# First layer's routed experts: grouped weight loads, two-row token packets, a split held for one operand only, and an unrolled loop

## The chip, the cores and the metric

One Trainium2 chip, one of its cores. TensorE does matrix products, VectorE and ScalarE elementwise work, GpSimd some elementwise work and the indirect transfers, SyncE issues the other transfers, and 16 DMA engines carry all of them between DRAM and the core's own memory. The metric is the time of one execution on the device, in microseconds.

## The reference

Two decoder layers over 16 sequences of 64 tokens of width 256. The part that matters is the feed-forward of the first layer, for T = 1024 tokens and 32 experts of hidden width 128, four experts a token. An expert has room for 256 tokens (C).

```python
H, I, E, K = 256, 128, 32, 4
def _moe_core(x, gate_w, w13, w2):
    T = x.shape[0]
    N = T * K
    C = 2 * N // E
    ...
    buf = jnp.zeros((E, C, x.shape[1]), x.dtype).at[sorted_eid, pos].set(x[tok], mode='drop')
    gu = jnp.einsum('ech,ehf->ecf', buf, w13)
    g, u = jnp.split(gu, 2, axis=-1)
    act = jax.nn.silu(g) * u
    eo = jnp.einsum('eci,eih->ech', act, w2)
    out_slots = eo[sorted_eid, pos]
    routed = jnp.zeros_like(x).at[tok].add(out_slots * flat_w[order][:, None])
    return routed
shared = jax.nn.silu(x @ shared_gate_w) * (x @ shared_up_w) @ shared_down_w
out = residual + (routed + shared).reshape(B, S, Hd)
```

Before it come self attention and cross attention of the first layer; behind it causal attention, grouped cross attention and a dense mixture of the second layer.

## The kernel before

The function `moe_slots` holds the first layer's feed-forward, in two stages, each a block of five engine programs with a barrier between blocks.

**Routing.** The tokens are normalised, the four experts of each are found, and each token gets a slot number. GpSimd writes the token rows to their slots in DRAM (`slots_in`, 32 experts of CAP = 256 slots, 1 KB a row) by 32 indirect transfers, half of them issued in this block. In this stage the shared expert's weights and those of experts 0 and 1 are loaded and split: a float32 weight, scaled by 64, becomes a float16 high part and a float16 low part, since the products for gate and up are done in three float16 passes (`PASSES`: high by high, low by high, high by low).

**Experts.** First the second half of the indirect transfers is issued, while TensorE, ScalarE and VectorE do the shared expert; some steps of the sine tables for a later stage (`rope.angles`, `rope.rounded`, `rope.reduced`) stand in VectorE's program there. When all 32 transfers have landed (`scattered`), the loop over the 32 experts begins. For expert k:

- SyncE: `load_x` (256 KB of tokens into one of two buffers `xg`), `load_g` (gate and up weights, 256 KB, two buffers `rg`), `load_d` (down weights, 128 KB, two buffers `rd`), `store` (256 KB of results from `yo`). In period k it issues `load_x(k+3)`, `load_g(k+3)`, `load_d(k+2)`, `store(k-1)`, each behind its own wait and all in one queue. Tokens and results go as rows of 256 values, 1 KB each.
- TensorE: `hidden(k)`, 12 float16 products of 256 columns; `turn(k+2)`, 4 float32 transposes of the tokens of expert k+2; `down(k-1)`, 6 float16 products.
- ScalarE: `silu(k)`, `x_high(k+2)`, `a_high(k)` (high part of the activations), `y_out(k-1)` (result out of PSUM).
- VectorE: `times_up(k)`; `high_g(k+2)`, two passes over the gate and up weights (high part, and the scaled float32 in place); `x_low(k+2)`; `a_low(k)`; `high_d(k+1)`, two passes over the down weights.
- GpSimd: `low_g(k+2)` and `low_d(k+1)`, the low parts of both weights.

A dynamic loop (`Fori`) runs 26 of the 32 periods; three at either end are written out. Behind the loop stand `rope.shifted` on VectorE, `rope.sines` on ScalarE and, once all stores have landed, the first indirect fetch of result rows on GpSimd. PSUM buffers `p_x`, `p_h`, `p_y` are double, by the parity of k. The order of each engine's work is the order in which the code is written, and semaphores tie the engines together.

## Time and profile before

| | |
|---|---|
| median of 3 runs | 1099.77 us (1099.46 to 1103.67) |
| the profiled execution | 1104.6 us, its span 1102.8 us |
| TensorE busy | 845.6 us, 77% |
| VectorE busy | 722.0 us, 65% |
| ScalarE busy | 486.8 us, 44% |
| GpSimd busy | 384.1 us, 35% |
| second block of `moe_slots` | 242.8 to about 391.5 us |
| expert loop, first token load issued to last result out of PSUM | 270.15 to 383.41 us |

The times of single steps below are from the profiled execution, and places in it are microseconds from the start of its span.

### The profile page before, as it was taken

The numbers are of one execution on the slowest core, as the hardware profiler recorded it, in microseconds if no ns is written. First come the engines' busy times: TensorE is split into PE (matmuls) and PEld (weight loads), VectorE is DVE, ScalarE is ACT, GpSimd is POOL, SyncE is SP. The second block draws the span as 40 slices with busy tenths as digits, with TensorE's granted clock in tenths as the row PEclk, the third lists the DMA queues.
The fourth block names the chain that finished last, engine by engine and source line by source line (L and its number), as shares of the span: only waits on it lengthen the run. The fifth ranks groups of instructions, "written<-read, shape, count | busy, mean of one in ns | idle before, by whom it ended". The sixth has DMA issues, their size and how long they took to land. (4 is left out here: it accounts for less than half of the span.)

```text
span 1102.8 us, 17200 instructions
## 1 busy us (share of the span) xinstructions
PE 845.6 (77%) x5527; PEld 555.5 (50%) x5534; DVE 722.0 (65%) x1519; ACT 486.8 (44%) x1241; POOL 384.1 (35%) x348
## 2 busy tenths in 40 slices
PE   3995884343877716886788899888747999999997
PEld 2774663221666514663466667666633444444443
DVE  2772795654899916864778887776264655665565
ACT  0762441311555414552456555555343445454543
POOL 1110475366455465331544444343011121212120
PEclk9995897556999958996899999999857999999999
DMA  9900000222788621100000000000015443434441
GB/s 319 400 1 1 1 2 3 61 79 88 245 280 270 221 69 46 40 1 0 1 1 1 1 0 0 0 1 1 1 46 135 113 130 103 133 103 130 112 107 39
DMA packets 49346, 90.64 MB, mean 82 GB/s; under 512 B 7046, under 2 KB 30089, under 8 KB 48778
## 3 DMA queue, kind: packets, MB, share of 16 engines
q1 hardware_dynamic: 46218, 81.63, 23.8%
q0 software_dynamic: 3072, 8.30, 2.4%
q8 instruction: 31, 0.51, 0.2%
q14 instruction: 25, 0.20, 0.1%
HBM read 67.71 MB, written 22.29 MB: 82 GB/s over the span
## 5 line engine op out<-in xcount | busy, mean ns | idle before, releaser
L1182 POOL TENSOR_TENSOR m1ws<-m1raw,m1ws 128x768 f16<-128x768 f32 x33 | 55.0, 1668 | 219.1 <-ACT m1raw L1185 219.1
L716 POOL TENSOR_TENSOR xqr<-xqr,xt 128x512 f32<-128x512 f32 x48 | 61.2, 1275 | 140.0 <-DVE xt L1052 140.0
L1492 DVE TENSOR_TENSOR m1sg<-m1sg,m1Wb 128x512 f32<-128x512 f32 x66 | 62.2, 943 | 62.5 <-ACT m1sg L1410 52.0
L1452 PE MATMUL m1pg<-m1hs,m1ws 128*128 128x512 f16 x396 | 97.5, 383 | 3.9 <-PEq L58 3.9
L1463 PE MATMUL m1py<-m1ap,m1ws 128*128 128x512 f16 x396 | 96.3, 379 | 1.4 <-DVE m1ap L1504 1.4
L1452 PE MATMUL m1pu<-m1hs,m1ws 128*128 128x512 f16 x396 | 96.8, 381 | 0.0
L1414 ACT ACTIVATE m1ap<-m1ac 128x512 f16<-128x512 f32 x66 | 41.6, 630 | 117.2 <-DVE m1ac L1498 117.2
L1504 DVE TENSOR_TENSOR m1ap<-m1ac,m1ap 128x512 f16<-128x512 f32 x66 | 45.7, 692 | 45.9 <-ACT m1ap L1414 45.9
L1452 PEld LDWEIGHTS m1pg<-m1hs,m1ws 128*128 128x128 f16 x396 | 38.9, 98 | 51.4 <-issue 5.4
L1463 PEld LDWEIGHTS m1py<-m1ap,m1ws 128*128 128x128 f16 x396 | 38.6, 98 | 48.6 <-DVE m1ap L1504 2.3
L1452 PEld LDWEIGHTS m1pu<-m1hs,m1ws 128*128 128x128 f16 x396 | 39.0, 98 | 47.5 <-issue 1.4
L771 ACT ACTIVATE xsq<-xpr 128x512 f32<-128x512 f32 x48 | 28.8, 600 | 73.5 <-PE xpr L879 73.5
L916 PE MATMUL xpo<-xwo,xOT 128*128 128x256 f32 x256 | 59.6, 380 | 0.7 <-ACT xOT L791 0.7
L879 PE MATMUL xpr<-xparts,xhs 128*128 128x512 f16 x192 | 49.8, 399 | 7.8 <-DVE xkv L1032 5.2
L781 ACT ACTIVATE xE<-xps,xnb 128x128 f32<-128x128 f32 x128 | 45.4, 379 | 23.5 <-DVE xnb L1073 23.5
L1048 DVE TENSOR_REDUCE xss<-xsq 128x4 f32<-128x512 f32 x48 | 32.8, 682 | 34.9 <-ACT xsq L771 34.5
L916 PEld LDWEIGHTS xpo<-xwo,xOT 128*128 128x128 f32 x256 | 47.1, 190 | 7.2 <-ACT xOT L791 1.1
L879 PE MATMUL xpr<-xparts,xkv 128*128 128x512 f16 x192 | 46.5, 379 | 3.5 <-DVE xt L1052 3.5
L2009 PE MATMUL m0ph<-m0xs,m0wg 128*128 128x256 f16 x384 | 48.5, 277 | 0.6 <-DVE m0xs L2057 0.6
L1595 POOL TENSOR_TENSOR m0wg<-m0rg,m0wg 128x512 f16<-128x512 f32 x32 | 36.9, 1154 | 32.6 <-DVE m0rg L2046 32.6
L1498 DVE SCALAR_TENSOR_TENSOR m1ac<-m1pu,m1sg 128x512 f32<-128x512 f32 x66 | 45.7, 692 | 2.5
L1410 ACT ACTIVATE m1sg<-m1pg 128x512 f32<-128x512 f32 x66 | 39.3, 596 | 16.8 <-PE m1pg L1452 16.8
(315 smaller groups left out, 2056.5 us busy)
## 6 DMA issues: line engine op xcount, KB each, us to landing
m1Wb<-wt_dram SPq DMA_DIRECT2D x66, 256.0 KB, 3.9
m1raw<-in_m_w SPq DMA_DIRECT2D x33, 384.0 KB, 4.2
slots_in<-zeros SPq DMA_DIRECT2D x1, 8192.0 KB, 26.7
m0rg<-in_m_wgu SPq DMA_DIRECT2D x32, 256.0 KB, 3.7
m0xg<-slots_in SPq DMA_DIRECT2D x32, 256.0 KB, 3.7
slots_out<-m0yo SPq DMA_DIRECT2D x32, 256.0 KB, 2.8
m0rd<-in_m_wd SPq DMA_DIRECT2D x32, 128.0 KB, 3.1
xwo<-in_x_wo SPq DMA_DIRECT2D x1, 2048.0 KB, 18.6
```

Source lines behind the costliest of these rows:

```text
L716: pool.tensor_tensor(blk, blk, t2[:, k % 2, :, :], ALU.add).then_inc(add_ok, 1)
L781: ins = act.activation(E[:, c, :], p_s[k % 2][:, i, :], ACT.Exp, bias=nb[:, c:c + 1], scale=XSCALE, accum_out=sm[:, c:c + 1])
L879: ins = pe.matmul(p_r[k % 2][:, :, :].rearrange("p h d -> p (h d)"), lhs, rhs, start=(i == 0), stop=(i == 5))
L916: ins = pe.matmul(p_o[u][:, 0:D], OT[:, h, :, :].rearrange("p b q -> p (b q)"), wo[:, h, :], start=(h == 0), stop=(h == XH - 1))
L1182: pool.tensor_tensor(ws[:, u, 1, :], raw[:, u, :], ws[:, u, 0, :], ALU.subtract).then_inc(prep_ok, 1)
L1414: act.activation(ap[:, q, 0, :], ac[:, q, :], ACT.Copy).then_inc(ah_ok, 1)
L1452: ins = pe.matmul(bank[:, :], part(ws, u, sw, c, which), hs[:, sh, c, CH * q:CH * q + CH], start=(k == 0), stop=(k == 5))
L1463: ins = pe.matmul(p_y[c][q][:, :], ws[:, u, sw, GU + P * c:GU + P * c + P], ap[:, q, sa, :], start=(first and k == 0), stop=(last and k == ...
L1492: dve.tensor_tensor(sg[:, q, :], sg[:, q, :], Wb[:, u, CH * q:CH * q + CH], ALU.mult).then_inc(sw_ok, 1)
L1498: dve.scalar_tensor_tensor(ac[:, q, :], p_u[q][:, :], 1.0 / (H_UP * W_UP), sg[:, q, :], ALU.mult, ALU.mult).then_inc(act_ok, 1)
L1504: dve.tensor_tensor(ap[:, q, 1, :], ac[:, q, :], ap[:, q, 0, :], ALU.subtract).then_inc(al_ok, 1)
L2009: ins = pe.matmul(p_h[u][:, which, :], wg[:, u, sw, P * (2 * c + which):P * (2 * c + which) + P], xs[:, u, sx, c, :], start=(i == 0), stop ...
```

## The change

- The weights lie in DRAM so that one transfer brings two experts' gate and up weights (`m0_wgu`, 512 KB, 4 KB a partition) or four experts' down weights (`m0_wd`, 512 KB, 4 KB a partition). There are three buffers of the first kind (`NG`) and two of the second (`ND`), all five filled during routing, behind `rope.load`.
- A partition holds two neighbouring slots instead of slots 128 apart, so that a token or result transfer moves 2 KB a partition. Four token buffers (`NX`) instead of two.
- The down product is done in float32, straight from the loaded weights `rd` and the activations `ac`: `high_d`, `low_d`, `a_high`, `a_low` and their tiles are gone, and `down` has 2 products instead of 6.
- The gate and up split is one step on ScalarE (`g_high`) and one on VectorE (`g_low`, with the scaling inside); GpSimd does nothing in the loop. For experts 0 and 1 it is done at the start of the second block instead of in routing.
- The loop is written out for all 32 experts.
- `rope.rounded`, `rope.reduced` and `rope.shifted` stand inside the expert loop, behind experts 4, 8, 11, 14, 17, 20 and 23.

```diff
-        rg = m.sb("m0rg", [P, 2, GU])
-        rd = m.sb("m0rd", [P, 2, D])
+        NG, ND, NX = 3, 2, 4
+        rg = m.sb("m0rg", [P, NG, 2, GU])
+        rd = m.sb("m0rd", [P, ND, 4, D])
         wg = m.sb("m0wg", [P, 2, 2, GU], F16)
-        wd = m.sb("m0wd", [P, 2, 2, D], F16)
...
+        def load_g(sp, j):
+
+            if j >= NG:
+                sp.wait_ge(gl_ok, 2 * (j - NG + 1))
+            sp.dma_start(rg[:, j % NG, :, :], a["m0_wgu"][j, :, :, :]).then_inc(gin[j % NG], 16)
+
+        def load_d(sp, j):
+
+            if j >= ND:
+                sp.wait_ge(y_ok, 4 * (j - ND + 1))
+            sp.dma_start(rd[:, j % ND, :, :], a["m0_wd"][j, :, :, :]).then_inc(din[j % ND], 16)
...
-                    load_g(sp, 0, 0)
-                    load_g(sp, 1, 1)
-                    load_d(sp, 0, 0)
-                    load_d(sp, 1, 1)
                     rope.load(sp)
+                    for j in range(NG):
+                        load_g(sp, j)
+                    for j in range(ND):
+                        load_d(sp, j)
...
-                    low_g(pool, 0, 0)
-                    low_g(pool, 1, 1)
-                    low_d(pool, 0, 0)
...
+            def slots_of(dram, k):
+
+                return dram[k * CAP:k * CAP + CAP, :].rearrange("(p s) d -> p s d", s=ST)
...
+                    def load_x(k):
+                        if k >= NX:
+                            sp.wait_ge(xt_ok, k - NX + 1)
+                        sp.dma_start(xg[:, k % NX, :, :], slots_of(slots_in, k)).then_inc(xin[k % NX], 16)
+
+                    def store(k):
                         sp.wait_ge(yo_ok, k + 1)
...
+                    for k in range(NX):
+                        load_x(k)
+                    for k in range(E0):
+                        if k >= 1 and k + NX - 1 < E0:
+                            load_x(k + NX - 1)
+                        if k % 2 == 0 and k // 2 + NG < E0 // 2:
+                            load_g(sp, k // 2 + NG)
+                        if k % 4 == 0 and k > 0 and k // 4 + ND - 1 < E0 // 4:
+                            load_d(sp, k // 4 + ND - 1)
+                        if k >= 1:
+                            store(k - 1)
+                    store(E0 - 1)
...
+                    def g_high(k):
+                        act.wait_ge(gin[k // 2 % NG], 16 * (k // 2 // NG) + 16)
+                        act.activation(wg[:, k % 2, 0, :], rg[:, k // 2 % NG, k % 2, :], ACT.Copy, scale=W_UP).then_inc(gh_ok, 1)
...
+                    for k in range(E0):
+                        silu(k)
+                        if k + 2 < E0:
+                            g_high(k + 2)
+                            x_high(k + 2)
+                        if k >= 1:
+                            y_out(k - 1)
...
+                    def down(k):
+                        u = k % 2
+                        pe.wait_ge(act_ok, k + 1)
+                        pe.wait_ge(din[k // 4 % ND], 16 * (k // 4 // ND) + 16)
...
                         for s in range(ST):
-                            for i, (sw, sa) in enumerate(PASSES):
-                                ins = pe.matmul(p_y[u][:, s, :], ap[:, u, sa, P * s:P * s + P], wd[:, u, sw, :],
-                                                start=(i == 0), stop=(i == 2))
+                            ins = pe.matmul(p_y[u][:, s, :], ac[:, u, P * s:P * s + P], rd[:, k // 4 % ND, k % 4, :], start=True, stop=True)
                         ins.then_inc(y_ok, 1)
...
+                    def g_low(k):
+                        dve.wait_ge(gh_ok, k + 1)
+                        dve.scalar_tensor_tensor(wg[:, k % 2, 1, :], rg[:, k // 2 % NG, k % 2, :], W_UP, wg[:, k % 2, 0, :],
+                                                 ALU.mult, ALU.subtract).then_inc(gl_ok, 1)
...
                         if q == 1:
-                            rope.rounded(dve)
+                            g_low(0)
+                            g_low(1)
...
+                    for k in range(E0):
+                        times_up(k)
+                        if k + 2 < E0:
+                            g_low(k + 2)
+                            x_low(k + 2)
+                        if k == 4:
+                            rope.rounded(dve)
+                        if k in (8, 11, 14):
+                            rope.reduced(dve, (8, 11, 14).index(k))
+                        if k in (17, 20, 23):
+                            rope.shifted(dve, (17, 20, 23).index(k))
```

VectorE before, one of the experts that are written out (`m0ac` is `times_up`, `m0wg` and `m0rg` are `high_g`, `m0xs` is `x_low`, `m0ap` is `a_low`, `m0wd` and `m0rd` are `high_d`):

```order
L2062 SCALAR_TENSOR_TENSOR m0ac<-m0ph,m0sg 128x256
L2045 TENSOR_SCALAR m0wg<-m0rg 128x512
L2046 TENSOR_SCALAR m0rg<-m0rg 128x512
L2057 SCALAR_TENSOR_TENSOR m0xs<-m0px,m0xs 128x512
L2067 TENSOR_TENSOR m0ap<-m0ac,m0ap 128x256
L2052 TENSOR_SCALAR m0wd<-m0rd 128x256
L2053 TENSOR_SCALAR m0rd<-m0rd 128x256
```

VectorE of the changed kernel at the same place, two experts and the first of the moved steps:

```order
L2015 SCALAR_TENSOR_TENSOR m0ac<-m0ph,m0sg 128x256
L2003 SCALAR_TENSOR_TENSOR m0wg<-m0rg,m0wg 128x512
L2008 SCALAR_TENSOR_TENSOR m0xs<-m0px,m0xs 128x512
L2015 SCALAR_TENSOR_TENSOR m0ac<-m0ph,m0sg 128x256
L2003 SCALAR_TENSOR_TENSOR m0wg<-m0rg,m0wg 128x512
L2008 SCALAR_TENSOR_TENSOR m0xs<-m0px,m0xs 128x512
L612 TENSOR_SCALAR turns<-turns 128x1536
L613 TENSOR_SCALAR turns<-turns 128x1536
```

Seven steps an expert became three, and the two steps of `rope.rounded` now stand behind expert 4.

SyncE's queue before, one written-out period and the start of the next:

```order
L1883 DMA m0xg<-slots_in 128x2x256
L1586 DMA m0rg<-in_m_wgu 128x512
L1591 DMA m0rd<-in_m_wd 128x256
L1887 DMA slots_out<-m0yo 128x2x256
L1883 DMA m0xg<-slots_in 128x2x256
```

SyncE's queue of the changed kernel, four periods from the load of expert 7's tokens on:

```order
L1857 DMA m0xg<-slots_in 128x512
L1587 DMA m0rg<-in_m_wgu 128x1024
L1593 DMA m0rd<-in_m_wd 128x1024
L1861 DMA slots_out<-m0yo 128x512
L1857 DMA m0xg<-slots_in 128x512
L1861 DMA slots_out<-m0yo 128x512
L1857 DMA m0xg<-slots_in 128x512
L1587 DMA m0rg<-in_m_wgu 128x1024
L1861 DMA slots_out<-m0yo 128x512
L1857 DMA m0xg<-slots_in 128x512
L1861 DMA slots_out<-m0yo 128x512
```

A token load still comes right behind the store of the period before; of the weight loads, one of each pair and three of each four are gone, and the ones left are larger.

## Rows read from the trace of the kernel before

**Rows 1.** The page's first part: busy time, share and instructions of each engine.

```profile
PE 845.6 (77%) x5527; PEld 555.5 (50%) x5534; DVE 722.0 (65%) x1519; ACT 486.8 (44%) x1241; POOL 384.1 (35%) x348
```

**Rows 2.** Windows: length, busy of PE, PEld, DVE, ACT, POOL; clock, DMA share, GB/s.

```profile
28.00:52.00 24.00, 22.43 (x249) 17.98 (x248) 17.95 (x47) 17.03 (x65) 3.83 (x6) 0.96 1.02 420
...
283.00:372.00 89.00, 70.41 (x587) 56.55 (x586) 85.61 (x189) 47.67 (x107) 48.81 (x54) 1.00 0.85 273
...
1097.00:1099.00 2.00, 0.59 (x6) 0.36 (x4) 1.40 (x4) 0.00 (x0) 0.00 (x0) 1.00 0.82 269
```

**Rows 3.** Timeline, VectorE, one expert: start, length, line, tile and shapes.

```profile
322.06 0.78 DVE L2045 TENSOR_SCALAR m0wg<-m0rg 128x512 f16<-128x512 f32 x1
322.76 0.41 DVE L2046 TENSOR_SCALAR m0rg<-m0rg 128x512 f32<-128x512 f32 x1
323.10 0.68 DVE L2057 SCALAR_TENSOR_TENSOR m0xs<-m0px,m0xs 128x512 f16<-128x512 f32 x1
323.70 0.99 DVE L2067 TENSOR_TENSOR m0ap<-m0ac,m0ap 128x256 f16<-128x256 f32 x1
...
325.02 0.41 DVE L2062 SCALAR_TENSOR_TENSOR m0ac<-m0ph,m0sg 128x256 f32<-128x256 f32 x1
325.35 0.78 DVE L2045 TENSOR_SCALAR m0wg<-m0rg 128x512 f16<-128x512 f32 x1
```

**Rows 4.** Timeline, TensorE, turn and down; in brackets the idle time before.

```profile
344.56 0.66 PE L1997 MATMUL m0px<-ident,m0xg 128*128 128x128 f32 x4 [0.42 <-DMA m0xg<-slots_in]
345.05 0.82 PE L2023 MATMUL m0py<-m0wd,m0ap 128*128 128x256 f16 x6
...
348.60 0.66 PE L1997 MATMUL m0px<-ident,m0xg 128*128 128x128 f32 x4 [1.42 <-DMA m0xg<-slots_in]
```

**Rows 5.** Timeline, ScalarE and then SyncE's queue at the same place.

```profile
346.05 0.59 ACT L1950 ACTIVATE m0yo<-m0py 128x512 f32<-128x512 f32 x1
...
344.40 0.38 SPq L1883 DMA_DIRECT2D m0xg<-slots_in  x1
...
346.81 0.41 SPq L1887 DMA_DIRECT2D slots_out<-m0yo  x1
347.77 0.38 SPq L1883 DMA_DIRECT2D m0xg<-slots_in  x1
```

**Rows 6.** The tile view of m0xg, its last line: the 32 token loads.

```profile
DMA to landing us min/median/max: 2.6/3.7/4.4
```

**Rows 7.** Timeline, TensorE: gate and up products of experts 0, 1, 31, then a down.

```profile
275.61 2.74 PE L2009 MATMUL m0ph<-m0xs,m0wg 128*128 128x256 f16 x12 [0.63 <-DVE m0xs L2057]
...
278.99 1.57 PE L2009 MATMUL m0ph<-m0xs,m0wg 128*128 128x256 f16 x12
...
378.63 1.47 PE L2009 MATMUL m0ph<-m0xs,m0wg 128*128 128x256 f16 x12
379.94 0.82 PE L2023 MATMUL m0py<-m0wd,m0ap 128*128 128x256 f16 x6
```

**Rows 8.** Timeline, TensorE, a later stage: float32 products of 256 columns, two records each.

```profile
792.36 7.17 PE L916 MATMUL xpo<-xwo,xOT 128*128 128x256 f32 x32 [0.69 <-ACT xOT L791]
```

**Rows 9.** Page, part 5: line, shapes, count, busy us, mean ns, idle before.

```profile
L1504 DVE TENSOR_TENSOR m1ap<-m1ac,m1ap 128x512 f16<-128x512 f32 x66 | 45.7, 692 | 45.9 <-ACT m1ap L1414 45.9
```

**Rows 10.** Timeline before the loop: GpSimd's indirect transfers, then VectorE beside them.

```profile
260.33 2.25 POOL L1603 DMA_INDIRECT slots_in<-m0h,slot  x1 [0.30 <-issue]
262.89 1.49 POOL L1603 DMA_INDIRECT slots_in<-m0h,slot  x1 [0.30 <-issue]
...
266.48 0.97 POOL L1603 DMA_INDIRECT slots_in<-m0h,slot  x1 [0.30 <-issue]
...
261.78 3.55 DVE L618 SCALAR_TENSOR_TENSOR red<-turns,red 128x1536 f32<-128x1536 f32 x2
```

**Rows 11.** Timeline behind the loop: last result out of PSUM, first fetch.

```profile
382.81 0.60 ACT L1950 ACTIVATE m0yo<-m0py 128x512 f32<-128x512 f32 x1 [0.90 <-PE m0py L2023]
...
386.50 1.06 POOL L1548 DMA_INDIRECT rows<-slots_out,slot  x1 [5.79 <-DMA slots_out<-m0yo]
```

More of the change, by code:

```diff
@@ L1842, in moe_slots @@
         with e.stack:
[L1843 removed]
+            xg = e.sb("m0xg", [P, NX, ST, D])
             xs = e.sb("m0xs", [P, 2, 2, DC, CAP], F16)
@@ L2028, in _ @@
-                    turn(1, 1)
-                    def period(k, u):
-                        hidden(k, u)
-                        if has(k + 2):
-                            turn(k + 2, u)
-                        if has(k - 1):
-                            down(k - 1, 1 - u)
-                    periods(pe, period)
-                    down(E0 - 1, 1)
+                    turn(0)
+                    turn(1)
+                    for k in range(E0):
+                        hidden(k)
+                        if k + 2 < E0:
+                            turn(k + 2)
+                        if k >= 1:
+                            down(k - 1)
@@ L2081, in _ @@
                                                  ALU.mult, ALU.add).then_inc(sx_ok, 1)
-                    for i in range(3):
-                        rope.reduced(dve, i)
-                    x_low(0, 0)
-                    x_low(1, 1)
-                    def period(k, u):
-                        times_up(k, u)
-                        if has(k + 2):
-                            high_g(k + 2, u)
-                            x_low(k + 2, u)
-                        a_low(k, u)
-                        if has(k + 1):
-                            high_d(k + 1, 1 - u)
-                    periods(dve, period)
-                    for i in range(3):
-                        rope.shifted(dve, i)
+                    x_low(0)
+                    x_low(1)
+                    for k in range(E0):
+                        times_up(k)
+                        if k + 2 < E0:
+                            g_low(k + 2)
[6 more added lines that the diff above has]
+                            rope.shifted(dve, (17, 20, 23).index(k))
                     dve.wait_ge(sx_ok, NT)
```

178 lines of the change are left out of this document (48 added, 130 removed).

## Prediction

> **What bounds the kernel now.** I read the busy line first, then the windows of the expert loop, then one expert of it on each engine, then the wait that TensorE shows there, and last the work ahead of the loop and behind it. TensorE is busy most over the whole span [rows 1], but an average says little of this stage: from 283 to 372 us VectorE is busy 85.61 of 89 us, TensorE 70.41, ScalarE 47.67, GpSimd 48.81, and the DMA engines 0.85 of the time at 273 GB/s [rows 2].
>
> One expert on VectorE starts its steps at 322.06, 322.76, 323.10 and so on, with no idle time noted, and the same step comes again at 325.35 [rows 3]. So the period is 3.29 us and VectorE fills it. Of it 0.92 us goes to the step of L2067, 256 columns, whose record is 0.99 us long, while L2062 with as many columns takes 0.41. Over the whole loop, expert 0's products start at 275.61 and expert 31's at 378.63 [rows 7]: 103.0 us for 31 steps, 3.32 each.
>
> TensorE waits in this loop too, 0.42 and 1.42 us before two neighbouring turns, each time for the token load [rows 4]. That wait costs nothing while VectorE is the bound, but it shows a second loop that is nearly as long. Follow it: turn starts at 344.56, down at 345.05 (0.50 later), the copy out of PSUM at 346.05 (1.00) for 0.59, the store is issued at 346.81 (0.17 after its end), the next token load at 347.77 (0.96; the other half of the periods have 0.62, mean 0.79) [rows 4, 5]. The load issued at 344.40 let the turn at 348.60 start, 4.2 us later; the landing is 3.7 us in the median, 2.6 at least, 4.4 at most [rows 6]. This loop spans two experts. With landing L, twice the period is 0.50 + 1.00 + 0.59 + 0.17 + 0.79 + L = 3.05 + L. The measured 3.3 asks L = 3.5, near the median. So the two loops close almost together, and removing the VectorE work alone frees little: the token loop is next.
>
> **What the change does to each engine, per expert.**
>
> VectorE keeps times_up (0.33 from start to start), x_low (0.60) [rows 3] and gets g_low, 512 columns from two operands: nearest is L1504, 0.69 us [rows 9]. At most 1.7 us. The moved table steps are 1.8 us at the largest (3.55 for two [rows 10]) and come in seven of 32 periods, beside more than 1.2 us that VectorE then has free in each; the work that they delay is needed a period later. I cost them at nothing. With less free time they would cost up to 0.6 us each, 4 us in all.
>
> ScalarE loses a_high and gets g_high, 512 columns, as large as y_out's 0.59 us [rows 5]. With silu and x_high it comes to about 2.2 us, not the bound. GpSimd has nothing left.
>
> TensorE: hidden stays, 1.31 us from its start to the next group (378.63 to 379.94 [rows 7]); turn 0.50 [rows 4]; down becomes two float32 products of 256 columns. A later stage does 16 of those (two records each) in 7.17 us [rows 8], 0.45 each, so 0.90 where six float16 products now end in 0.82. The floor of TensorE is 1.31 + 0.50 + 0.90 = 2.71 us.
>
> DMA: 896 KB an expert as before, but in 352 pieces instead of 768. At today's 273 / 0.85 = 321 GB/s for a full queue that is 2.86 us. A stretch with mostly 4 KB pieces ran at 420 GB/s with the share at 1.02; small stores at the end ran at 269 with 0.82, 328 for a full queue [rows 2]. Between these bounds, 2.2 and 2.9 us. DMA is below or just above TensorE's floor, not far over it.
>
> The Trainium skill (DMA: Bandwidth & Descriptors, Where 436 GB/s comes from) says that transfers between DRAM and a core's own memory are held to about 358 GB/s; the 420 GB/s in [rows 2] speak against that as a ceiling. By the page an expert's 917,504 bytes would take 2.56 us, still under TensorE's floor.
>
> **The token loop afterwards.** The code still puts load_x(k+3) behind store(k-2) in the one queue, four buffers or not: the buffers would allow it earlier, the order does not. So this loop remains. Its parts: turn 0.50; down to the copy 0.90 plus the same lag of 0.18 plus the end of the last product, 1.21 in all; copy 0.59; 0.17; store to load 0.50, since no loop registers are computed (an estimate: the issue takes 0.38 to 0.41 [rows 5]); sum 2.97. Twice the period is 2.97 + L.
>
> L is the unknown. Bound below: 2.6, the least one measured. Above: 3.7, today's median, if larger pieces bring nothing, since 512 KB weight loads now stand in the same queue. Against that, three in four periods have no load_d and every second no load_g, so most token loads queue only behind their store. I take the middle, 3.15. Period (2.97 + 3.15) / 2 = 3.06 us; with 2.6 it is 2.79, with 3.7 it is 3.34.
>
> The Trainium skill (DMA: Bandwidth & Descriptors, Anatomy of one DMA) gives 2.0 us plus bytes over 436 GB/s for one DMA of the GpSimd path. That is 2.60 for 256 KB, and the least landing in [rows 6] agrees. If every load kept to it, the sum below would end near 1080 us.
>
> **The sum, against the profiled execution's 1104.6 us.**
> - Loop. First interval 3.38 us, at TensorE's lower clock, kept [rows 7]. The next three on preloaded tokens at TensorE's floor, 8.1. Then 26 at 3.06, 79.6. The last without a turn 2.2. Together 93.3 instead of 103.0: 9.7 us less.
> - Ahead of the loop. The loop waits for the last indirect transfer. Three of these take 2.25, 1.49 and 1.49 us (two of the latter) where undisturbed ones take 0.97, just while VectorE does rope.reduced [rows 10]; with it moved, 1.28 + 0.52 + 0.52 = 2.3 us less. TensorE, ScalarE and VectorE wait there anyway, so all of it is gained. The two g_low steps take the place of rope.rounded, which disturbs too: I set these against each other, with up to 1.3 us, the worst of the three, either way.
> - Routing. Six steps less on ScalarE and three on GpSimd, beside VectorE's work; 0.1 us or so, left out. The larger preloads are issued at the start of routing and first read in the second block; nothing for them.
> - End. Between silu and down a_high and a_low fall out (about 0.9 us), down gets longer by 0.2 to 0.4: 0.5 us less. The moved rope.shifted frees nothing, since the first fetch on GpSimd waits for the last store, 386.50 against a copy that starts at 382.81 [rows 11].
>
> Sum 12.5 us: 1092.1 for the profiled execution. That one was 4.8 us above the median of the runs; a saving in one stage is the same in both, so 1099.8 - 12.5 = 1087.3 us.
>
> The Trainium skill (GPSIMD Engine Reference, Specifications) says that GpSimd shares its interface with VectorE when that runs an instruction with two inputs from the core's memory or in a two-port mode. The slow transfers in [rows 10] agree. By this rule g_low(0) and g_low(1), with two such inputs, slow them again: up to 1.3 of the 2.3 us would come back, and the time would be 1088.6.
>
> **The rivals.**
> - *The token load lands fast and TensorE is the bound.* L at 2.6 gives 26 x 0.27 = 7.0 us more, 1080.3; TensorE's floor gives 8.8 to 9.1 us more, 1078.4. For it: half of the DMA pieces are gone. Against: stores and loads still meet in each period, and the least landing is rare now.
> - *The larger pieces bring nothing, or don't become larger on the chip.* L stays at 3.7, the period is 3.34, and the loop gives only 9.7 - 7.3 = 2.4 us. With the head and the end 5.2 us: 1094.6. For it: at 0.85 the queue is loaded today, and 512 KB in one piece of queue delays what follows by up to 1.6 us.
> - *Slower: the token loads queue behind the weights.* If the queue never empties at 321 GB/s, a token load stands behind its store (0.8 us) and on average 384 KB of weights (1.2 us). With the least landing that is 4.6 us, the period 3.79, and the loop 26 x 0.73 = 19.0 us longer than forecast: 1106.3. It turns to a loss where the mean landing passes 4.1 us (26 / 2 x 0.96 = 12.5). Against: 2.86 us of transfer in a period of over 3 leaves gaps, so the queue does empty.
> - *The code written out is fetched too slowly*, or some cost of that kind that no row shows. From 28 to 52 us written-out code ran beside a DMA share of 1.02, with TensorE busy 22.43 of 24 us [rows 2]. It would take 0.5 us an expert to spoil the gain, 1100 or over.
>
> **How the numbers follow.** Forecast, landing of 2.9 to 3.45 us, times 1084 to 1092: 0.45. Fast landing or TensorE's floor, 1078 to 1084: 0.27. Landing as today or more, 1092 to 1099: 0.19, of which 0.07 is still below 1094.3. Queueing behind weights and slower: 0.05. Code or unseen costs: 0.04. What a measurement can tell from no change is about 0.5%, 5.5 us. So faster 0.79, same 0.15, slower 0.06. The range of 8 in 10 leaves out the floor's last step and the slower cases: 1079 to 1097.
>
> **What would show it.** VectorE's busy share in the loop falls to about 0.55 and no step waits for it. TensorE's turn still waits for m0xg in most periods, by some 0.35 us; if it doesn't, the period is near 2.7 and the first rival is right. The landing of m0xg near 3.15 and the time from store to token load near 0.5 are the two terms to read. The last indirect transfer ahead of the loop starts 2.3 us earlier. The forecast is wrong if another wait stands before hidden or down: for m0wg, m0rd, or for y_out, which also waits for the store of two experts before.

## The result, and the profile after

The changed kernel takes 1097.78 us in the median of 17 runs (1093.66 to 1101.40), the kernel before 1101.54 us beside it (17 runs). The ratio is 0.9968, 95% interval 0.9955 to 0.9980: some 3.5 us less, where 12.5 were forecast. 1097.78 lies 10.5 us above the forecast of 1087.3 and 0.8 us above the end of its range.

The profiled execution has a span of 1096.0 us, that of before 1102.8. It splits at three places that can be read on both sides. Expert 0's products start 3.85 us earlier (275.61 to 271.76 us), expert 31's only 1.61 us earlier (378.63 to 377.02), and the first fetch on GpSimd 2.42 us earlier (386.50 to 384.08) [rows 7, 11]. So the part ahead of the loop gave 3.85 us, **the loop took back 2.24**, and the end gave 0.81. The other 4.4 us of the two spans' difference lie behind the first fetch, in stages that the change doesn't touch. From the first fetch to the end it is 716.3 us in the one profile of before, and 710.4 to 713.8 us in those of the changed kernel and of the fourteen experiments, whose code is the same there. So this part varies by itself by over 3 us, and nothing is built on it.

The page's first line, then the window over the loop (length, busy of PE, PEld, DVE, ACT, POOL; clock, DMA share, GB/s), to be held against [rows 1, 2]:

```profile
PE 844.8 (77%) x5463; PEld 555.5 (51%) x5470; DVE 678.4 (62%) x1397; ACT 490.4 (45%) x1235; POOL 323.1 (29%) x284
```

```profile
283.00:372.00 89.00, 72.16 (x504) 59.12 (x503) 53.56 (x83) 50.14 (x101) 0.00 (x0) 0.96 0.75 253
```

VectorE fell from 85.61 to 53.56 of 89 us and GpSimd from 48.81 to nothing: the work is gone as it should. TensorE's busy time hardly rose, the DMA share fell to 0.75, and the granted clock is no longer 1.00. No engine is the bound by its busy time. The waits of TensorE in that window, and the tile view of m0xg over the whole run (who waited, then the landing):

```profile
PE m0px L1959 <- DMA m0xg<-slots_in: 16.8, 9, 3.0
```

```profile
  PE m0px L1959: 29.6, 11
...
DMA to landing us min/median/max: 2.6/3.8/5.9
```

TensorE waits for tokens 16.8 us, in nine waits of up to 3.0. The largest landing rose from 4.4 [rows 6] to 5.9 us. Where nothing is late the loop runs as hoped, faster than the floor of 2.71 that I worked out: expert 3's products start 2.62 us behind expert 2's. Timeline of TensorE there:

```profile
276.72 1.47 PE L1972 MATMUL m0ph<-m0xs,m0wg 128*128 128x256 f16 x12
278.03 0.60 PE L1959 MATMUL m0px<-ident,m0xg 128*128 128x128 f32 x4
278.47 1.03 PE L1986 MATMUL m0py<-m0rd,m0ac 128*128 128x256 f32 x4
279.34 1.47 PE L1972 MATMUL m0ph<-m0xs,m0wg 128*128 128x256 f16 x12
```

One long wait, first on TensorE, then on SyncE's queue, then the landing of the one load issued at 344.14:

```profile
341.58 0.66 PE L1959 MATMUL m0px<-ident,m0xg 128*128 128x128 f32 x4 [0.46 <-DMA m0xg<-slots_in]
...
344.26 0.60 PE L1959 MATMUL m0px<-ident,m0xg 128*128 128x128 f32 x4
...
350.04 0.66 PE L1959 MATMUL m0px<-ident,m0xg 128*128 128x128 f32 x4 [3.01 <-DMA m0xg<-slots_in]
```

```profile
341.32 0.45 SPq L1587 DMA_DIRECT2D m0rg<-in_m_wgu  x1
343.14 0.33 SPq L1593 DMA_DIRECT2D m0rd<-in_m_wd  x1
343.77 0.33 SPq L1861 DMA_DIRECT2D slots_out<-m0yo  x1
344.14 0.43 SPq L1857 DMA_DIRECT2D m0xg<-slots_in  x1
```

```profile
DMA to landing us min/median/max: 5.9/5.9/5.9
```

The token load stands behind two weight loads of 512 KB, issued in the 2.8 us ahead of it, and a store of 256 KB. While it is under way the DMA engines are never free, a share of 1.00 in the window that holds it:

```profile
344.20:350.00 5.80, 2.83 (x23) 2.24 (x20) 3.81 (x6) 2.80 (x6) 0.00 (x0) 1.00 1.00 296
```

Read one by one, the loads of experts 12, 16, 20, 24 and 28 landed after 5.9, 5.6, 5.9, 5.9 and 5.8 us: every fourth, the one behind load_g and load_d in one period. Those of experts 14, 18, 22, 26 and 30, which lie two experts further, took 2.8 to 3.3 us. The turns that wait over 2 us are those of experts 12, 16, 20, 24 and 28.

### The profile page after: what moved, and what is told of

Same layout as the page of the kernel before. It is cut to its first block and busy times, and to the rows that moved or that the text cites. A ratio compares the mean times of both kernels' runs of the same rounds, so it can differ in the third digit from the quotient of the medians.

```text
span 1096.0 us, 16150 instructions
## 1 busy us (share of the span) xinstructions
PE 844.8 (77%) x5463; PEld 555.5 (51%) x5470; DVE 678.4 (62%) x1397; ACT 490.4 (45%) x1235; POOL 323.1 (29%) x284
## 5 line engine op out<-in xcount | busy, mean ns | idle before, releaser
L1548 POOL DMA_INDIRECT rows<-slots_out,slot x32 | 33.0, 1031 | 128.3 <-DMA slots_out<-m0yo 119.0
```

## The experiments

In the tables of this section the **period** is the start of turn(31) less that of turn(5), over 26; the **mean landing** is over the token loads from expert 7 or 8 on, each read by itself (which of the two it is matters by less than 0.1 us); the **chain** is c plus that landing, over the number of periods between the store that releases a token load and its turn. c runs from a turn to the issue of the next token load of its chain; for the changed kernel it is read here as 324.34 - 321.79 = 2.55 us. Timeline of TensorE, ScalarE and SyncE's queue:

```profile
321.79 0.66 PE L1959 MATMUL m0px<-ident,m0xg 128*128 128x128 f32 x4 [2.46 <-DMA m0xg<-slots_in]
...
322.29 1.03 PE L1986 MATMUL m0py<-m0rd,m0ac 128*128 128x256 f32 x4
...
323.35 0.60 ACT L1906 ACTIVATE m0yo<-m0py 128x512 f32<-128x512 f32 x1 [0.27 <-PE m0py L1986]
...
323.98 0.32 SPq L1861 DMA_DIRECT2D slots_out<-m0yo  x1
324.34 0.43 SPq L1857 DMA_DIRECT2D m0xg<-slots_in  x1
```

| kernel | us, median (runs) | ratio to before, 95% | mean landing | chain | period | clock 283 to 360 |
|---|---|---|---|---|---|---|
| before | 1101.54 (17) | 1 | 3.54 | 3.30 | 3.35 | 1.00 |
| changed | 1097.78 (17) | 0.9968 (0.9955 to 0.9980) | 3.90 | 3.23 | 3.51 | 0.98 |
| e1 token load earlier | 1078.13 (4) | 0.9819 (0.9793 to 0.9845) | 4.62 | 2.39 | 2.85 | 1.00 |
| e4 no weights | 1081.52 (4) | 0.9843 (0.9812 to 0.9873) | 2.97 | 2.76 | 2.84 | 1.00 |
| e2 cut by partitions | 1095.15 (10) | 0.9968 (0.9949 to 0.9987) | 4.31 | 3.43 | 3.45 | 1.00 |
| e7 expert by expert | 1091.02 (9) | 0.9920 (0.9895 to 0.9945) | 3.80 | 3.18 | 3.23 | 1.00 |
| e11 down weights only so | 1088.61 (6) | 0.9914 (0.9890 to 0.9938) | 3.68 | 3.12 | 3.21 | 1.00 |
| e13 down load a period later | 1089.52 (6) | 0.9907 (0.9885 to 0.9930) | 3.78 | 3.17 | 3.20 | 1.00 |
| e6 1 KB token rows | 1100.68 (10) | 1.0011 (0.9988 to 1.0033) | 4.08 | 3.32 | 3.81 | 0.93 |
| e3 weights on ScalarE's queue | 1110.98 (4) | 1.0105 (1.0071 to 1.0139) | 4.53 | 3.54 | 4.05 | 0.91 |
| e8 tables ahead again | 1100.62 (10) | 1.0004 (0.9975 to 1.0032) | 3.93 | 3.24 | 3.65 | 0.91 |

(For before, c is the prediction's 3.05.) Every run stands against runs of the kernel before on the same chip.

**e1_x_early.** The four token buffers allow the next load one place earlier than the order does.

```diff
-                        if k >= 1 and k + NX - 1 < E0:
-                            load_x(k + NX - 1)
+                        if k + NX < E0:
+                            load_x(k + NX)
```

> The changed kernel with each token load issued one period earlier: load_x(k+4) instead of load_x(k+3) stands ahead of the store in period k, which its four buffers allow. Theory A (a token load lands late when it stands behind 512 KB weight loads in the one queue, and it is issued too late to bear that): the longest wait of a turn in the changed kernel is 3.0 us and the load now gets about 2.6 us more, so nearly all of the 18 us of waits inside the loop go, and the loop's 31 steps fall from 105 to 81 to 87 us: 1077 to 1083 us. Theory B (the DMA engines can't carry more than the 253 GB/s that they do in the loop): the period stays near 3.4 us, 1095 to 1098 us.

Measured: 1078.13 us, by the ratios 0.0149 x 1100 = 16 us under the changed kernel (20 by the medians, which are of different chips). Its window over most of the loop, and two of its waits there:

```profile
283.00:360.00 77.00, 70.97 (x528) 60.38 (x525) 54.17 (x86) 50.92 (x106) 0.00 (x0) 1.00 0.84 291
```

```profile
ACT m0yo L1906 <- DMA slots_out<-m0yo: 8.4, 6, 2.5
...
PE m0px L1959 <- DMA m0xg<-slots_in: 5.0, 5, 1.9
```

The landings got longer (mean 4.62, up to 7.1) and yet TensorE's waits fell to 5.0 us, since the chain now has three periods. It alone would allow 2.39 us; TensorE needs 2.62, and with the waits that are left the period came down to 2.85. The loop's 31 steps take 86.8 us, 268.71 to 355.47, in the upper part of what theory A gave. So it is the token load's lead that the changed kernel lacks.

**e4_no_weights.** load_g and load_d are left out of the loop; experts from 6 (gate, up) and 8 (down) on work with weights that are already there.

```diff
-                        if k % 2 == 0 and k // 2 + NG < E0 // 2:
-                            load_g(sp, k // 2 + NG)
-                        if k % 4 == 0 and k > 0 and k // 4 + ND - 1 < E0 // 4:
-                            load_d(sp, k // 4 + ND - 1)
...
+                        if k // 2 < NG:
                             act.wait_ge(gin[k // 2 % NG], 16 * (k // 2 // NG) + 16)
...
+                        if k // 4 < ND:
                             pe.wait_ge(din[k // 4 % ND], 16 * (k // 4 // ND) + 16)
```

> The changed kernel without any weight load inside the loop: experts from 6 on use the gate and up weights, from 8 on the down weights, that already lie in the buffers. The token traffic and the order are unchanged. Theory A: landing of the token loads at most 3.3 us, no turn waits 1 us, period 2.65 to 2.85, 1076 to 1084 us. If waits of some 0.4 us stand before most turns, the token loop itself (store, then load) has a part of its own beside the weights, 1084 us or over. Theory B predicts the same as A here, since the bytes fall by a third.

Measured: 1081.52 us. The window, and the landing:

```profile
283.00:360.00 77.00, 73.41 (x539) 60.98 (x539) 56.32 (x88) 52.71 (x108) 0.00 (x0) 1.00 0.55 181
```

```profile
DMA to landing us min/median/max: 2.6/2.8/4.4
```

With the weights gone the landing falls to 2.8 in the median: the weights are what token loads queue behind. And still this kernel, with 384 of an expert's 896 KB left out, is not faster than e1 with all of them. The short chain costs 0.2 us a period (2.84 against 2.62) even with the queue little more than half used. The time and the period came as expected, but not each step: the tokens of experts 12 and 17 landed after 3.9 and 4.0 us, where at most 3.3 was expected, and their turns waited 1.0 and 1.1 us. What held them up isn't known.

**e2_pieces.** The same 4 KB packets, but each 512 KB load cut by partitions: 64 at a time for the gate and up weights, 32 for the down weights, one piece of each per period.

```diff
-            sp.dma_start(rg[:, j % NG, :, :], a["m0_wgu"][j, :, :, :]).then_inc(gin[j % NG], 16)
+            for q in range(2) if piece is None else (piece,):
+                sp.dma_start(rg[64 * q:64 * q + 64, j % NG, :, :], a["m0_wgu"][j, 64 * q:64 * q + 64, :, :]).then_inc(gin[j % NG], 16)
...
-                        if k % 2 == 0 and k // 2 + NG < E0 // 2:
-                            load_g(sp, k // 2 + NG)
+                        if k // 2 + NG < E0 // 2:
+                            load_g(sp, k // 2 + NG, k % 2)
```

> The changed kernel with its weight loads cut by partitions: 512 KB of gate and up weights in two pieces of 64 partitions, 512 KB of down weights in four of 32, one piece of each a period, still 4 KB in one packet. Order and time of the token loads unchanged. Theory A (queueing behind the large loads): the worst landing of a token load falls from 5.9 to about 4 us and the stall of up to 3 us in every fourth period goes, 1084 to 1090 us, at the cost of more issues on SyncE. Theory B (total DMA rate): same bytes, same rate, 1096 to 1099 us.

Measured: 1095.15 us, not told apart from the changed kernel. The window, and the same one of the changed kernel:

```profile
283.00:360.00 77.00, 61.27 (x441) 49.36 (x440) 48.97 (x74) 44.93 (x88) 0.00 (x0) 1.00 0.90 259
...
283.00:360.00 77.00, 63.06 (x449) 51.68 (x448) 49.05 (x75) 44.78 (x90) 0.00 (x0) 0.98 0.79 263
```

The DMA engines are busier (0.90) and move no more: 259 / 0.90 = 288 GB/s for a full queue, against 263 / 0.79 = 333 in the changed kernel. The two chains are alike now (the mean landing is 4.42 us for even experts and 4.32 for odd ones, and the chain fits, 3.43 and 3.45), but landings are longer, up to 6.3 us where about 4 was expected. So this run neither confirms nor refutes that lumps cost; it changed the rate too.

**e7_single_loads.** The loads cut by experts instead: one expert's gate and up weights (2 KB a partition) and one expert's down weights (1 KB) in each period, over all 128 partitions.

```diff
+                sp.dma_start(rg[:, j % NG, q, :], a["m0_wgu"][j, :, q, :]).then_inc(gin[j % NG], 16)
...
+                sp.dma_start(rd[:, j % ND, q, :], a["m0_wd"][j, :, q, :]).then_inc(din[j % ND], 16)
```

> The changed kernel with the weights fetched one expert at a time, in every period, in 2 KB pieces (gate and up) and 1 KB pieces (down) over all 128 partitions, as before the change, into the same buffers and no later than now. If the lumps of 512 KB cost more than the larger pieces bring, it is faster than the changed kernel, 1088 to 1094 us. If what counts is the mean amount that stands ahead of a token load, it is the same, 1095 to 1099 us, as it was with weight loads cut by partitions.

Measured: 1091.02 us, some 5 us under the changed kernel by the ratios (0.0048 x 1100), give or take 3. Smaller packets, more of them, and faster.

**e6_rows_1k.** Token and result transfers as before, slots 128 apart, 1 KB pieces.

```diff
-                return dram[k * CAP:k * CAP + CAP, :].rearrange("(p s) d -> p s d", s=ST)
+                return dram[k * CAP:k * CAP + CAP, :].rearrange("(s p) d -> p s d", p=P)
```

> The changed kernel with the old placement of slots: a partition holds slots 128 apart, so token and result transfers move 1 KB pieces again; all else as changed. If the size of the pieces sets the rate of the queue, as the theory of queueing needs, landings grow and the loop gets 3 to 10 us longer: 1100 to 1108 us. If the pieces don't matter, 1096 to 1099 us.

Measured: 1100.68 us, by the ratios 4.7 us over the changed kernel. So the 2 KB token rows do gain, on the transfers that are waited for, while the larger weight loads cost. Not all of it need be the landings: the clock was lower here, too (0.93).

**e3_act_queue.** Weight loads issued by ScalarE, behind y_out, in its own queue.

```diff
                         if k >= 1:
                             y_out(k - 1)
+                        if k % 2 == 0 and k // 2 + NG < E0 // 2:
+                            load_g(act, k // 2 + NG)
+                        if k % 4 == 0 and k > 0 and k // 4 + ND - 1 < E0 // 4:
+                            load_d(act, k // 4 + ND - 1)
```

> The changed kernel with the weight loads of the loop issued by ScalarE behind y_out, so that they go through its queue and no longer stand ahead of token loads in SyncE's. Theory A: a token load shares the engines with a weight load instead of waiting for all of it, worst landing 4 to 5 us, half of the waits go, 1085 to 1092 us. Theory B: no change, 1096 to 1099 us. If the issue of a transfer by ScalarE costs it 0.5 us or more in its order, y_out and the store get later and it can be slower than 1099 us.

Measured: 1110.98 us, the slowest of all. Landings of up to 7.4 us, waits of up to 4.6. The window:

```profile
283.00:360.00 77.00, 57.50 (x374) 45.83 (x372) 42.42 (x64) 37.56 (x76) 0.00 (x0) 0.91 0.68 228
```

A second queue gave no way round: a token load that is issued after the weights still lands late. Why it is worse than one queue isn't settled, since the issues also moved to another place in time.

**e8_tables_ahead.** rope.rounded and rope.reduced stand ahead of the loop again, the rest is as changed.

```diff
-                        if k == 4:
-                            rope.rounded(dve)
-                        if k in (8, 11, 14):
-                            rope.reduced(dve, (8, 11, 14).index(k))
...
+                    rope.rounded(dve)
+                    for i in range(3):
+                        rope.reduced(dve, i)
                     x_low(0)
```

> The changed kernel with rope.rounded and rope.reduced back ahead of the expert loop, beside the last indirect transfers. If moving them is what made the loop begin 3.85 us earlier, by letting GpSimd issue its transfers undisturbed, the loop begins 2.3 to 3.9 us later and the time is 1100 to 1102 us. If the earlier begin comes from elsewhere, 1097 to 1098 us.

Measured: 1100.62 us, by the ratios 4.0 us over the changed kernel; the two intervals, 0.9975 to 1.0032 and 0.9955 to 0.9980, overlap a little. GpSimd's first and last indirect transfer and two slow ones between (the one at 258.43 stands beside rope.rounded alone), here, then the same in the changed kernel with the transfer beside g_low(0) and g_low(1):

```profile
241.85 2.68 POOL L1597 DMA_INDIRECT slots_in<-m0h,slot  x1 [3.65 <-POOLq L58]
...
258.43 1.89 POOL L1597 DMA_INDIRECT slots_in<-m0h,slot  x1 [0.30 <-issue]
260.62 2.22 POOL L1597 DMA_INDIRECT slots_in<-m0h,slot  x1 [0.31 <-issue]
...
266.72 0.97 POOL L1597 DMA_INDIRECT slots_in<-m0h,slot  x1 [0.30 <-issue]
```

```profile
243.12 2.67 POOL L1597 DMA_INDIRECT slots_in<-m0h,slot  x1 [3.65 <-POOLq L58]
...
249.92 1.14 POOL L1597 DMA_INDIRECT slots_in<-m0h,slot  x1 [0.30 <-issue]
...
264.16 0.97 POOL L1597 DMA_INDIRECT slots_in<-m0h,slot  x1 [0.30 <-issue]
```

```profile
249.53 1.29 DVE L2003 SCALAR_TENSOR_TENSOR m0wg<-m0rg,m0wg 128x512 f16<-128x512 f32 x2
```

From the first to the last transfer it is 24.87 us here and 21.04 in the changed kernel: 3.83 us. That is what moving the steps is worth ahead of the loop. (Expert 0's products start only 2.76 us later here, 274.52 against 271.76, since this execution's first transfer started 1.27 us earlier.) The time doesn't show it as cleanly. Its difference of 4.0 us is known to some 3 us only, and in the profile the loop was slower too, 3.65 us a period against 3.51, at a clock of 0.91.

**e11_single_d.** Only the down weights expert by expert; the gate and up loads stay at 512 KB.

```diff
-                        if k % 4 == 0 and k > 0 and k // 4 + ND - 1 < E0 // 4:
-                            load_d(sp, k // 4 + ND - 1)
+                        if k >= 4 and k // 4 + ND - 1 < E0 // 4:
+                            load_d(sp, k // 4 + ND - 1, k % 4)
```

> The changed kernel with only the down-projection's weights loaded expert by expert (128 KB each period); the gate and up weights stay in 512 KB loads every second period. In the changed kernel the longest landings of the tokens stood behind a gate-and-up load and a down load in a row, 1 MB, every fourth period. If it is this pair that costs, breaking it up gives most of e7's 6.8 us: 1091 to 1093 us. If every 512 KB load costs alike, a third of them is gone and some 2 us with them: 1095 to 1097. If the number of loads on the queue costs (24 more issues of about 0.4 us each on the Sync engine): slower than 1098.

Measured: 1088.61 us. The ratio, 0.9914, is not told apart from e7's 0.9920: breaking up the down load alone gives e7's gain. That the 512 KB gate and up loads do no harm by themselves is shown to within some 3 us only.

**e13_d_odd.** Nothing cut: the 512 KB down load is issued one period later, in a period without a gate and up load.

```diff
-                        if k % 4 == 0 and k > 0 and k // 4 + ND - 1 < E0 // 4:
+                        if k % 4 == 1 and k > 1 and k // 4 + ND - 1 < E0 // 4:
```

> The changed kernel with each 512 KB down-projection load issued one period later, at k = 5, 9, 13 and so on, so that it never follows a gate-and-up load in the same period. Bytes, sizes and number of loads are as in the changed kernel. Two chains of token loads alternate, one of even and one of odd experts; in the changed kernel every landing of 5.9 us fell into the same chain, with 2.8 or 2.9 between: (2 x 2.55 + 5.9 + 2.9) / 4 = 3.48 us a period, measured 3.51. If it is this chain that sets the loop, landings of about 4.4 and 3.7 in the one and 4.5 and 2.8 in the other give 3.30, and 26 x 0.2 = 5 us less: 1092 to 1093 us. If only the mean landing counts, nothing changes: 1098. If a down load is late where it is issued a period later, TensorE waits for m0rd and it is slower: over 1099.

Measured: 1089.52 us, 0.0061 x 1100 = 6.7 us under the changed kernel, with the same bytes, sizes and number of loads. The mean landing fell only from 3.90 to 3.78, worth 26 x 0.06 = 1.6 us; even and odd experts' tokens now land after 3.81 and 3.83 us, where it was 4.26 and 3.64. The chain alone gave 5 us, which lies within the noise of the 6.7. A second thing changed with it: no wait was over 1.7 us and the clock stayed at 1.00. By the changed kernel's mean clock of 0.96 over 89 us, up to 0.04 x 89 = 3.6 us of the gain can be the clock's (an estimate); the times don't separate the two.

**e9_early_single.** e1 and e7 together.

> The token load one place earlier (as in e1) and the weights expert by expert (as in e7) together. Alone they took the time from the changed kernel's 1098 us to 1078 and 1091, 20 and 7 us. If both act through one thing, the token load that lands after TensorE's turn is due, they don't add: with the earlier load TensorE waited for tokens only 5.0 us in the 77 us that were looked at, so the single loads can give back that at most, 1073 to 1078 us. If the 512 KB loads cost something of their own, for example by holding up the stores, the gains add: about 1071 us. If the smaller packets cost more than the lumps once the lead is there, it is slower than e1: 1080 to 1083.

Measured: 1074.72 us (5 runs), ratio 0.9782 (0.9760 to 0.9804), the least median of all, 24 us under the kernel before. Its window, then turn(5) and turn(31) on the timeline:

```profile
283.00:340.00 57.00, 57.00 (x437) 49.87 (x436) 47.57 (x74) 41.56 (x88) 0.00 (x0) 1.00 1.00 350
```

```profile
280.99 0.60 PE L1961 MATMUL m0px<-ident,m0xg 128*128 128x128 f32 x4
...
349.02 0.60 PE L1961 MATMUL m0px<-ident,m0xg 128*128 128x128 f32 x4
```

68.03 us for 26 experts, 2.617 each: TensorE never idles from 283 to 340 us, and the DMA engines are full too, at 350 GB/s. Times don't tell whether the two gains add: by the ratios 16.4 and 5.3 us alone, 20.5 together, each within some 3. The trace does: TensorE's only wait for tokens is the one ahead of the loop, so both act through the one wait, and it is used up. Against e1 alone (0.9819) the intervals overlap; the trace of e1 has 5.0 us of that wait left, this one none, and the period fell from 2.85 to 2.62.

**e5_early_yo3, e10_early_single_yo3, e14_x_early5, e12_store_first.** Four tries for more, around e1 and e9. The first two have a third result buffer, the third a fifth token buffer and one more place of lead (its code is e1's with one number changed), the last the store ahead of the weight loads.

```diff
-            yo = e.sb("m0yo", [P, 2, ST, D])
+            yo = e.sb("m0yo", [P, NY, ST, D])
...
-        NG, ND, NX = 3, 2, 4
+        NG, ND, NX = 3, 2, 5
...
                         if k + NX < E0:
                             load_x(k + NX)
+                        if k >= 1:
+                            store(k - 1)
```

> Token loads one period earlier, as in the run of that name, and three result buffers yo instead of two. With the earlier loads alone, y_out waited 8.4 us in six places (2.5 us at most) for the store of two experts before, since that store now stands behind a token load and the weights. If these waits are on the path, up to 8 us more come off: 1070 to 1076 us. If the queue is simply full in those places, the wait moves on to a token load or to the weights and the time stays at 1077 to 1080 us.

> As e9, with a third result buffer. In e5 the third buffer took the waits of ScalarE for its store away and the time stayed at 1077.8 against 1078.1. Lead theory: the same again, within 1 us of e9. If the store is what is late once the tokens are in time: 2 to 4 us under e9.

> Five token buffers and the token load issued two places earlier than in the changed kernel (one earlier than in e1); the weights stay in 512 KB loads. The chain then has four periods for 2.55 us and the landing: at TensorE's 2.61 us a period that leaves 7.9 us for a landing, and the longest in e1 was 7.1. So no wait for tokens remains and the loop is 26 x (2.745 - 2.61) = 3.5 us shorter than in e1: 1074 to 1075, as e9. If the deeper queue only makes each landing longer, because loads stand behind more stores and weights, TensorE waits as long as in e1: 1078.

> As e9, with the store of the result issued ahead of that period's weight loads and behind the token load. The store no longer stands behind weights, so ScalarE's waits for its buffer (8.4 us in e1) go; the weights come one store later, with 3 and 2 groups of buffers as cover. Lead theory: within 1 us of e9, since the next token load is issued at the same place behind the same store. If stores are what is late: 2 to 4 us under e9, as e10. If the weights get late: TensorE or ScalarE waits for m0rg or m0rd appear and it is slower than e9.

Measured: e5 1077.76 us (4 runs, 0.9803, 0.9771 to 0.9836), e10 1076.22 (5, 0.9781, 0.9759 to 0.9803), e14 1078.42 (5, 0.9798, 0.9774 to 0.9823). None is told apart from e1 or e9: once the tokens are in time, more buffers bring nothing that these runs can tell. In e14 tokens are waited for twice, 0.8 us in all, but its landings grew to 5.42 in the mean from expert 8 on, and those of the stores from 3.83 in e1 to 4.14. Its time is the second one of its expectation, though not by that way, and its period is 2.84, as e1's. (The 2.745 in the expectation was counted from turn(6); from turn(5) e1 has 2.85.) The wait of ScalarE for a store that it shows from 283 to 360 us:

```profile
ACT m0yo L1906 <- DMA slots_out<-m0yo: 15.6, 10, 3.7
```

The queue's length moved the wait from one transfer to another. e12 took 1084.85 (4, 0.9862, 0.9837 to 0.9886), 9 us over e9, and shows the third case of its expectation. SyncE's queue, the landing of that load, and TensorE's weight load for the down product:

```profile
293.46 0.46 SPq L1595 DMA_DIRECT2D m0rd<-in_m_wd  x1
```

```profile
DMA to landing us min/median/max: 4.6/4.6/4.6
```

```profile
298.08 0.73 PEld L1988 LDWEIGHTS m0py<-m0rd,m0ac 128*128 128x128 f32 x4 [2.46 <-DVE m0ac L2017]
```

The wait is put down to VectorE, which had long been done; the load issued at 293.46 landed at 293.46 + 4.6 = 298.06, and TensorE went on at 298.08. The last quarter of a group of down weights came too late, since one semaphore stands for the group of four.

## Why the prediction was wrong

The direction was right, and ahead of the loop and behind it the gain was there and larger than forecast. The loop was wrong: it was to give 9.7 us and took 2.24. That the time ended only 0.8 us above the range is luck in part, since other terms erred the other way. Stage by stage:

- **The views and the second loop: right.** VectorE's work went and the token loop was next, with the turn waiting for m0xg. Its formula, with the c that was measured and the mean landing, holds where landings are even: in before, e2, e4, e7, e11 and e13 it is within 0.09 us of the measured period.
- **The constant of that loop, 2.97: 0.42 too large.** It is 2.55. From the store to the load it is 0.36 where I put 0.50, and down to the copy and copy to store came out shorter too. This term erred against the change, 26 / 2 x 0.42 = 5.5 us.
- **The step that failed is the landing L.** I took 3.15, the middle between the least, 2.6, and today's median, 3.7, which I held for the bounds. The mean is 3.90, outside them and longer than the 3.54 of before: 26 / 2 x 0.75 = 9.8 us. The argument for the middle was that three in four periods have no load_d and every second no load_g. That counts loads by number, but a load that comes half as often is twice as large: the bytes ahead of the token loads are the same. By that the mean should have stayed; why it rose is not settled. Even the spread loads of e7 land after 3.80. Not shown, but at hand: a token load now follows its store after 0.36 us, where it was 0.79, and so meets more of it in the queue.
- **A mean was the wrong thing to put in, too.** Turns alternate between two chains, of even and of odd experts, and TensorE takes them in turn, so the slower chain sets the pace of both. The double load falls on every fourth expert, always in one chain: (2 x 2.55 + 5.9 + 2.9) / 4 = 3.48 us, measured 3.51, where the mean gives 3.23. That is 26 x 0.25 = 6.5 us more. The three terms make 9.8 + 6.5 - 5.5 = 10.8 us, and 26 x (3.51 - 3.06) = 11.7 is what these 26 periods ran over; the 0.9 us left fit the low clock of two stretches (see the last section). e13 evens the chains with the same bytes, sizes and number of loads, and gains.
- **The rival "larger pieces bring nothing", 1094.6,** came within 3.2 us of the time, but not by its reason: the token rows do bring something (e6), the weight loads take more.
- **The rival "the token loads queue behind the weights"** had the mechanism. It was dismissed with "the queue does empty". It does, with the DMA share at 0.75; but it is full for the one load in four that then sets the period. The kernel stayed on the winning side of its turning point, 4.1, but that is luck: the point assumes the constant of 2.97 and a mean landing, and both were off. The slower chain's landings have a mean of 4.26. What saved the gain is the shorter constant, and the 1.9 us more that came ahead of the loop and behind it.
- **Ahead of the loop: 2.3 forecast, 3.85 measured.** 0.41 is that the first transfer of the block starts earlier (243.53 to 243.12). That can be chance: in the experiments' traces it starts anywhere from 241.56 to 243.25. From there to the last one it is 24.22 us before and 21.04 after, 3.18 less; 0.26 lies behind the last one. Besides rope.reduced, rope.rounded had slowed transfers, and I had set the g_low steps against it as equal. The block's first transfer, the two beside rope.rounded and the last, on GpSimd's timeline of the kernel before:

```profile
243.53 2.65 POOL L1603 DMA_INDIRECT slots_in<-m0h,slot  x1 [3.68 <-POOLq L58]
...
250.32 1.61 POOL L1603 DMA_INDIRECT slots_in<-m0h,slot  x1 [0.30 <-issue]
252.23 1.41 POOL L1603 DMA_INDIRECT slots_in<-m0h,slot  x1 [0.30 <-issue]
...
267.75 0.97 POOL L1603 DMA_INDIRECT slots_in<-m0h,slot  x1 [0.30 <-issue]
```

  They lost 0.64 and 0.44 us. Not all of the 0.64 need be rope.rounded's, since a step on m0sap runs at 250.24, too; but in e8 the transfer at 258.43, beside rope.rounded alone, took 1.89. The one transfer beside g_low(0) and g_low(1) took 1.14 instead of 0.97 in the changed kernel. By the Trainium skill (GPSIMD Engine Reference, Specifications) GpSimd shares its interface with VectorE when that has two inputs from the core's memory. The traces agree, but by less than the 1.3 that I gave as the most: 0.17 us for these two steps in the changed kernel, and up to 0.5 in the experiments, where the transfer there took 1.05 to 1.48.
- **TensorE's floor, the cost of VectorE's moved steps, the code written out: right.** 2.62 instead of 2.71; e9 runs 26 experts in a row at 2.617 with the table steps among them and all code written out.
- **The end: 0.5 forecast, 0.81 measured.** Nothing hangs on it.

By the Trainium skill (DMA: Bandwidth & Descriptors, Anatomy of one DMA), whose formula is for the GpSimd path, one would estimate 2.60 us for a transfer of this size. The trace agrees where only a store is ahead of it: e4 has 2.6 at least and 2.8 in the median. With weight loads ahead a landing here took up to 5.9 us.

## What to carry to other kernels

Where a small load is waited for and large loads share its queue, ask for the landings of the worst chain, not for the mean over all. An estimate of the worst is the least landing plus what stands ahead in the queue: here 2.6 us and 1.25 MB at 333 GB/s, 6.5 us, where 5.9 was measured; part of it will have gone through by then. Larger but rarer loads make it worse at equal bytes when they fall together. Issuing the awaited load one place earlier was worth 16 us here and cost two lines; keeping two large loads out of the same period 7 us, by a changed remainder. When buffers are added, look whether the order of issue lets them be used: four token buffers were there, three were in use.

## What the runs showed of the hardware that was not expected

- **Clock.** After some of the long waits TensorE's products run slow. Before the products at 365.25 us the turn had waited 2.90 us; the timeline, then the window around them (the clock is the sixth number after the length):

```profile
363.86 0.66 PE L1959 MATMUL m0px<-ident,m0xg 128*128 128x128 f32 x4 [2.90 <-DMA m0xg<-slots_in]
...
365.25 2.77 PE L1972 MATMUL m0ph<-m0xs,m0wg 128*128 128x256 f16 x12
```

```profile
363.80:368.20 4.40, 4.34 (x22) 3.44 (x23) 0.69 (x1) 1.34 (x3) 0.00 (x0) 0.66 0.33 96
```

The granted clock is 0.66 there, so most of that stretch was at 1.2 GHz, and twelve products take 2.77 instead of 1.47 us. The length of the last wait doesn't decide it: the clock also fell behind the wait of 2.31 us at 306.72, and behind the longest, 3.01 us at 350.04, it stayed at 1.00. In the window from 283 to 360 us e13, with no wait over 1.7 us, kept 1.00; the changed kernel, with waits of up to 3.0, had 0.98; e3, with up to 3.9 there, had 0.91. The four kernels below 1.00 are also those whose period lies furthest above the chain's, if e1 is left aside, where TensorE's own 2.62 us is more than the chain. The traces show how much of that excess is the clock and how much the unevenness, when the slower chain is read by itself (means over the even experts from 8 to 30):

| kernel | c | landing | half of the sum | period |
|---|---|---|---|---|
| changed | 2.63 | 4.26 | 3.44 | 3.51 |
| e8 | 2.95 | 4.27 | 3.61 | 3.65 |
| e6 | 2.86 | 4.48 | 3.67 | 3.81 |
| e3 | 2.98 | 5.18 | 4.08 | 4.05 |

In these four a c of over 3.1 us, up to 3.88, stands only where the clock drops to its lower level at the turn or just behind it. So by c over 2.55 the low clock adds 0.04 us to a period in the changed kernel and 0.15 to 0.22 in the others; the slower chain's landing over the mean one adds 0.17 to 0.33.
- **Loads over part of the partitions.** In e2, 64 or 32 partitions with 4 KB each moved 288 GB/s for a full queue, together with the same tokens and results; in the changed kernel, with whole loads, it was 333.
- **The full queue.** With the token load early, loads and stores together ran at 350 GB/s over 57 us with the share at 1.00, more than the 321 and 328 of [rows 2] from which I had priced the transfers.
